# Start of a two-layer cross-attention kernel: order of the loads, one load for the constants, first values before the second keys, key stores from ScalarE

## The chip, the cores and the metric

One Trainium2 chip, all 8 cores, the same program on each. A batch of four sequences is split so that two cores share one sequence, each with its own half of the 512 latent rows. The metric is device time in microseconds (us) of the slowest core, as the median of several executions. Lower is better.

## The reference

Two attention layers follow each other. The change touches the beginning of the first one only; of the rest only its place behind it matters here.

```python
# layer 0: x = context (4, 1601, 512), latents (4, 512, 512), 16 heads of 32
h = concatenate([x, latents], axis=1)            # 2113 tokens
q = (latents @ q_w + q_b)
kv = (h @ kv_w + kv_b)                           # keys and values, interleaved
attn = softmax(where(mask, q . k / 32, -inf))
y = rmsnorm((attn . v) @ out_w + out_b + latents) * postnorm_w
y = gelu(y @ mlp_w1 + mlp_b1) @ mlp_w2 + mlp_b2 + latents
# layer 1: hidden = y, encoder = x, 32 heads of 16, 8 key heads
out = layernorm(gqa(y, x, mask) @ Wo + bo + y) * gamma + beta
```

All inputs are float32. The kernel keeps near float32 accuracy by splitting a number into a rounded high part and a low rest and multiplying in three products (high with high, high with low, low with high).

## The kernel before

`layer0_attention` writes one program for each engine, and all of them walk through the same list, `plan`, which `plan_layer0` makes. An engine handles the items that concern it, in the order of the list, and waits on semaphores for the others. So the list is the order of work on every engine. Its items ahead of the attention proper are:

- `K, g, c`: projection of the keys of head group g (four heads, 128 rows). For g = 0 the tokens come in five chunks of `hT` (`PR0`: 0, 400, 800, 1200, 1601, 2113), one plain float32 product from the raw weights (PE line 745). For g = 1 to 3 the tokens come in nine units of 256 (`TOK`), and each is a product in three parts from split weights `wks` and split tokens `tok` (36 matmuls for the three groups, PE line 732). ScalarE copies the result with its bias to SBUF (line 578), VectorE writes the low rest (line 656), and that second step frees the PSUM bank. The banks come from a ring of `NR` = 3 that the score products use too.
- `U, u`: unit u of the tokens is split, ScalarE writes the high part (line 589), GpSimd the low part (line 525).
- `F, g`: the key weights of group g are split, by ScalarE (line 582) and VectorE (line 661).
- `V, t`: values of token tile t, 12 matmuls (PE line 766) from `tok` and the split value weights `wvs`; VectorE adds the bias `bv` (line 647).
- `Q, 0`: the queries of the first group (ScalarE and VectorE as for K).
- `A, h, ...`: score products of heads 0 and 1 for their row maxima, from unit 5 on (`A_FROM`) strewn between the others (PE line 778, VectorE line 670). They need `stack(h)`, seven copies that SyncE (SP) issues (line 464) after `Q, 0`: three of queries, three of keys, one row block.
- `M, 0`: the maxima of head 0 are brought into rows (PE line 788, ScalarE line 594); the first attention step (PE line 803) waits for it.

The value weights are split ahead of the list, by ScalarE (line 558, four pieces) and VectorE (line 632, four pieces). Then, still ahead of the list, VectorE copies the identity (line 635) and computes the mask penalty in the partitions 96 to 127 (lines 637 to 640), for which it waits for the mask, `bv` and `tcol`.

All big loads are issued by SP in this order: key weights of group 0 (256 KB), chunk 0 of the tokens (800 KB), value weights (1024 KB), mask (200 KB), the other key weights (768 KB), chunks 1 to 3, the latents, the query weights. ScalarE issues nine loads of constants and biases first (lines 550 to 554), `bv` and `tcol` last.

The keys of groups 1 to 3 don't stay in SBUF: each piece lies in one of `KOUT` = 4 slots of the tile of the value weights, and SP stores it to `later_keys` in HBM (line 498, 27 stores). ScalarE waits before it writes a slot until the store of the piece four earlier has landed (`s_kout`). SP walks through the list too, so its stores and the 28 copies of `stack(0)` to `stack(3)` are issued in the order of the list.

Before, the order at the start of the list is `K00, U0, K01, U1, F1 to F3, V0, V1, K10, K20, K30, U2, K02, V2, V3, K11, K21, K31, U3, K03, ...` (`K01` is group 0, chunk 1; `K10` is group 1, unit 0). `Q, 0` stands in unit 4.

Of the kernel before, what the change touches and what calls it, by code (L numbers as in the profile page):

```python
# [46 lines left out]
L = LAT // SHARE  # L47
QT = L // P
S = 1601
# [3 lines left out]
A_FROM = 5  # L53
BIG = 1e30
# [43 lines left out]
LOWEST = -3e38  # L98
L1_SEMAPHORES = ["wo_in", "maskN_in", "bc_in", "stack_ones", "stack_zeros", "m_full", "a_full", "a_reduced",
# [237 lines left out]
def weight_slot(g):  # L337

    return (g + 3) % 4
# [14 lines left out]
def layer0_attention(nc, ctx, ios, keep, sem):  # L354
# [4 lines left out]
    def sb(name, shape, dt=F32):  # L359
        return ctx.enter_context(nc.sbuf_tensor("l0_" + name, shape, dt))  # L360
# [8 lines left out]
    tcol = sb("tcol", [P, 4])  # L369
# [26 lines left out]
    s_w, s_wv, s_c = (sem("l0_" + n) for n in ("w_in", "wv_in", "const_in"))  # L396
    s_tokens = [sem(f"l0_tokens_in{i}") for i in range(5)]
    s_bk_first, s_wk_first, s_wq_first, s_consts, s_scaled = (sem("l0_" + n) for n in ("bk_in", "wk_first_in", "wq_first_in", "consts_in", "bias_scaled"))
# [21 lines left out]
    to_dram = order([x for x in plan if x[0] == "K" and x[1]], "K")  # L420
# [41 lines left out]
    def _(sp):  # L462
# [9 lines left out]
        for i in range(1, 4):  # L472
            sp.dma_start(hT[:, :, PR0[i]:PR0[i + 1]], ios["ctxT"][:, :, PR0[i]:PR0[i + 1]]).then_inc(s_tokens[i], 16)
# [18 lines left out]
        for item in plan:  # L492

            if item in to_dram:
                _, g, u = item
                slot = to_dram[item] % KOUT
# [52 lines left out]
    def _(act):  # L549
        act.dma_start(keep["bk0"][:, :], ios["bk0"]).then_inc(s_bk_first, 16)  # L550
        for name in ("bq0", "ident", "sel", "b1", "bq1", "bk1"):
            act.dma_start(keep[name][:, :] if name != "sel" else sel[:, :, :], ios[name]).then_inc(s_consts, 16)
        act.dma_start(bv[:, :], ios["bv0"].partition_broadcast(P)).then_inc(s_c, 16)
        act.dma_start(tcol[96:128, :], ios["tcol"]).then_inc(s_c, 16)

        act.wait_ge(s_wv, 16)
        for ko in range(KO):
            act.activation(wvs[:, 0, ko, :], wv[:, ko, :], ACT.Copy).then_inc(s_whi, 1)
        act.wait_ge(s_bk_first, 16)
        for item in plan:  # L560

            if item[0] in "QKJ":
# [3 lines left out]
                if q and not g:  # L566
                    act.wait_ge(s_consts, 16 * 6)
# [16 lines left out]
            elif item[0] == "U":  # L584
                u, n = item[1], unit(item[1])
                act.wait_ge(s_tokens[chunk_of(u)], 16)
# [41 lines left out]
    def _(dve):  # L628
        dve.memset(ones[:, :], 1.0).then_inc(s_ones, 1)
        for ko in range(KO):  # L630
            dve.wait_ge(s_whi, ko + 1)
            dve.tensor_tensor(wvs[:, 1, ko, :], wv[:, ko, :], wvs[:, 0, ko, :].bitcast(F32), ALU.subtract)\
               .then_inc(s_wlo, 1)
        dve.wait_ge(s_consts, 16 * 6)
        dve.tensor_copy(keep["identR"][:, :], keep["ident"][:, :]).then_inc(s_scaled, 1)
        dve.wait_ge(s_c, 48)
        dve.tensor_scalar(pen[96:128, 0:S], mask[96:128, :], 0, -BIG, ALU.is_equal, ALU.mult).then_inc(s_pen, 1)
        dve.memset(pen[96:128, S:N0 + 1], 0.0).then_inc(s_pen, 1)
        dve.wait_ge(s_pen, 2)
        dve.tensor_scalar(qlast[96:128, :], pen[96:128, 0:L], 0.0, tcol[96:128, 2:3], ALU.mult, ALU.add).then_inc(s_last, 1)  # L640
        for item in plan:

            if item[0] == "V":
                n, t = va[item], item[1]
                r = rows(t, N0)
                dve.wait_ge(s_v, n)
                dve.tensor_tensor(V[0:r, t, :], psB[0:r, t % 4, :], bv[0:r, :], ALU.add).then_inc(s_vout, 1)
                if t < SLOTS:
                    dve.tensor_scalar(kst[96:128, t, :], pen[96:128, :], tcol[96:128, 0:1], tcol[96:128, 1:2],
                                      ALU.mult, ALU.add).then_inc(s_last, 1)  # L650
                if t == SLOTS:
                    dve.wait_ge(s_last, 1 + SLOTS)
# [62 lines left out]
    def _(pe):  # L715
        for item in plan:
# [18 lines left out]
            elif k in ("Q", "K"):  # L735
# [3 lines left out]
                if g:  # L739
                    pe.wait_ge(s_w, 16)  # L740
                else:
                    pe.wait_ge(s_wq_first if k == "Q" else s_wk_first, 16)
                    pe.wait_ge(s_tokens[4 if k == "Q" else item[2]], 16)
# [796 lines left out]
def two_layers(nc, ios):  # L1540
# [10 lines left out]
    with ExitStack() as outer:  # L1551
        def sb(stack, name, shape, dt=F32):
            return stack.enter_context(nc.sbuf_tensor(name, shape, dt))

        keep = {"ident": sb(outer, "ident", [P, P]), "sel": sb(outer, "sel", [P, 4, 32]),
                "identR": sb(outer, "identR", [P, P], F32R), "attnT": sb(outer, "attnT", [P, KO, L]),
                "hT": sb(outer, "hT", [P, KO, N0]),
                **{n: sb(outer, n, [P, w]) for n, w in (("b1", NF), ("bq1", KO), ("bk1", 1), ("bq0", KO), ("bk0", KO))},
                "proj": sb(outer, "proj", [P, 2 * N0 + 3 * L + D], F32R),

                **{n: sb(outer, n, [P, KO, D]) for n in ("tile_a", "tile_b", "tile_c")}}
        keep["k1"] = keep["proj"][:, 0:2 * N1].rearrange("p (a n) -> p a n", a=2)
# [16 lines left out]
def layout(inputs):  # L1579
# [29 lines left out]
    tcol = np.zeros((32, 4), np.float32)  # L1609
    tcol[2, 0] = 1  # L1610
    tcol[0:2, 1] = 1
    tcol[2, 2] = 1
# [4 lines left out]
    for half in range(4):  # L1617
        for d in range(D1):
            sel[32 * half + d, 1, D1 * (half % 2) + d] = 1
            sel[32 * half + D1 + d, 2, D1 * (half % 2) + d] = 1  # L1620
    shared = {
        "wq0": grouped(a["L0_xattn_q_w"]), "wk0": grouped(kvw[:, 0::2]), "wv0": ktiles(kvw[:, 1::2]),
        "bq0": cols(a["L0_xattn_q_b"]), "bk0": cols(kvb[0::2]), "bv0": np.ascontiguousarray(kvb[1::2]),
        "wo0": ktiles(a["L0_xattn_out_w"]), "ob0": a["L0_xattn_out_b"], "pw0": a["L0_xattn_postnorm_w"],
        "w1": np.ascontiguousarray(a["L0_xattn_mlp_w1"].reshape(KO, P, NF, P).transpose(2, 1, 0, 3).reshape(NF, P, D)),
        "b1": cols(a["L0_xattn_mlp_b1"]), "w2": np.ascontiguousarray(a["L0_xattn_mlp_w2"].reshape(NF, P, D)),
        "b2": a["L0_xattn_mlp_b2"],
        "wq1": ktiles(heads_apart(a["L1_xattn_Wq"])), "wk1": ktiles(a["L1_xattn_Wk"]), "wv1": ktiles(a["L1_xattn_Wv"]),
        "wo1": ktiles(by_half(a["L1_xattn_Wo"])), "bq1": cols(heads_apart(a["L1_xattn_bq"])), "bk1": cols(a["L1_xattn_bk"]),
        "bv1": a["L1_xattn_bv"], "bo1": a["L1_xattn_bo"], "gamma": a["L1_xattn_gamma"], "beta": a["L1_xattn_beta"],  # L1630
        "tcol": tcol, "sel": sel, "ident": np.eye(P, dtype=np.float32),
# [26 lines left out]
```

## Time and profile before

| what | us |
|---|---|
| three runs | 625.57, 638.28, 635.66 |
| their median | 635.66 |
| span of the profiled execution, slowest core (7) | 616.8 |
| spans of its eight cores | 602.6 to 616.8 |

The page of the profile gives the span of the profiled execution, from the first to the last instruction of a core, and no device time of that execution. What lies around the span is therefore known only as a difference: 8.8 us to the lowest run, 18.9 us to the median. In the rows, PE is the matmul engine and PEld its weight load, DVE is VectorE, ACT ScalarE, POOL GpSimd, SP SyncE; "SPq" and "ACTq" are DMAs that the engine issues. In a timeline each row is: start, length, engine, line, operation, what it writes and reads, shape, how many instructions are merged in the row, and in brackets how long the engine was idle before and what ended that. A float32 product that isn't in the rounded format shows as two records each, so the four products of a `K, 0, c` are "x8".

### The profile page before, as it was taken

The page shows a single profiled execution, that of the slowest core. Times are in us where ns is not written, and L with a number is a line of the kernel's source. Part 1 is how long each engine was busy: PE and PEld are TensorE (multiplying, and loading weights), DVE is VectorE, ACT ScalarE, POOL GpSimd, SP SyncE. Part 2 cuts the span into 40 slices and gives each one's busy share as a digit, 9 for nine tenths or more (in the row PEclk, how much of TensorE's full clock was granted, in tenths as well). Part 3 has the DMA queues.
Part 4 walks back from the last instruction along what each step waited for, and adds up shares of the span by engine and source line. Part 5 has one row for each costly group of instructions (what it writes and reads, how often), then busy time and mean ns, then how long its engine had stood idle before and what let it go on. Part 6 is the DMA issues. An engine that isn't in the chain of part 4 may idle for free. (4 is left out here: it accounts for less than half of the span.)

```text
span 616.8 us, 10011 instructions; the slowest of 8 cores (602.6 to 616.8 us)
## 1 busy us (share of the span) xinstructions
PE 555.2 (90%) x3568; PEld 351.8 (57%) x3568; DVE 387.5 (63%) x1029; ACT 299.9 (49%) x398; POOL 228.8 (37%) x132
## 2 busy tenths in 40 slices
PE   3399997699899999999968998899999999999993
PEld 1288896588566666655458997554444444444331
DVE  0464223255677778770358883778889889888645
ACT  1231120113465565565103233058888888889760
POOL 0121111102575565657000003086656546556301
PEclk9699999697999999999989999759999999999998
DMA  8921158621435435410493583470440431300000
GB/s 225 285 66 52 52 121 174 106 81 35 102 90 114 108 83 122 105 55 1 132 297 109 169 293 45 63 172 2 53 48 9 55 34 21 42 0 2 1 0 34
DMA packets 28815, 54.86 MB, mean 89 GB/s; under 512 B 6381, under 2 KB 18734, under 8 KB 26718
## 3 DMA queue, kind: packets, MB, share of 16 engines
q1 hardware_dynamic: 27566, 53.82, 36.9%
q10 hardware_dynamic: 1200, 0.41, 0.4%
q8 instruction: 28, 0.46, 0.3%
q14 instruction: 21, 0.17, 0.1%
HBM read 35.32 MB, written 7.02 MB: 69 GB/s over the span
## 5 line engine op out<-in xcount | busy, mean ns | idle before, releaser
L1382 DVE CUSTOM_DVE_ANT_0 tile_b<-l_psR,maskN 128x400 f32<-128x400 f32 (+1 forms) x256 | 133.2, 570 | 26.8 <-PE l_psR L1463 26.1
L1311 POOL TENSOR_TENSOR l_pt<-l_pt,l_maskT 128x1024 f32<-128x1024 f32 (+1 forms) x42 | 100.0, 2390 | 64.3 <-ACT l_pt L1337 64.3
L670 DVE TENSOR_REDUCE l_acc<-l_psR 128x1 f32<-128x424 f32 (+1 forms) x160 | 90.7, 591 | 29.4 <-PE l_psR L778 28.2
L619 ACT ACTIVATE l_pt<-l_psB 128x1024 f32<-128x1024 f32 x64 | 65.5, 1025 | 37.2 <-PE l_psB L803 37.0
L1463 PE MATMUL l_psR<-split_w,qst 64*128 64x400 f32 (+1 forms) x256 | 73.8, 461 | 2.8 <-DVE l_acc L1382 0.9
L1352 ACT ACTIVATE l_pt<-l_pt 128x1024 f32<-128x1024 f32 x64 | 67.2, 1057 | 13.0 <-DVE l_pt L1408 6.8
L778 PE MATMUL l_psR<-l_kst,l_qst 128*128 128x424 f32 (+1 forms) x160 | 57.7, 399 | 14.5 <-DVE tile_c L656 9.4
L1463 PEld LDWEIGHTS l_psR<-split_w,qst 64*128 64x128 f32 x256 | 35.4, 197 | 60.6 <-DVE l_acc L1382 45.9
L1509 PE MATMUL l_psO<-l_pt,V 128*32 128x512 f32 (+1 forms) x416 | 59.3, 604 | 0.8 <-ACT l_pt L1346 0.4
L525 POOL TENSOR_TENSOR l_tok<-hT,l_tok 128x1024 fp32r<-128x1024 f32 (+1 forms) x9 | 18.2, 2025 | 108.4 <-ACT l_tok L589 108.4
L578 ACT ACTIVATE tile_c<-l_psR,bk 128x256 fp32r<-128x256 f32 (+1 forms) x27 | 12.3, 457 | 86.0 <-PE l_psR L732 72.1
L542 POOL TENSOR_TENSOR l_chains<-l_pt 128x1024 f32<-128x1024 f32 x16 | 38.1, 2379 | 42.0 <-ACT l_pt L619 41.2
L766 PE MATMUL l_psB<-l_wvs,l_tok 128*128 128x512 f32 (+1 forms) x204 | 53.5, 418 | 0.0
L1491 PE MATMUL l_psB<-qst,split_w 64*128 64x512 f32 (+1 forms) x208 | 50.8, 426 | 0.3 <-ACT qst L1330 0.3
L803 PE MATMUL l_psB<-l_qst,l_kst 128*128 128x256 f32 (+1 forms) x272 | 48.4, 295 | 1.2 <-ACT l_pt L619 0.7
L542 POOL TENSOR_TENSOR tile_c<-l_pt 128x1024 f32<-128x1024 f32 x16 | 38.1, 2383 | 29.0 <-ACT l_pt L619 29.0
L1495 PE MATMUL l_psB<-l_maskP,identR 128*128 128x512 f32 x160 | 48.8, 427 | 0.0
L778 PEld LDWEIGHTS l_psR<-l_kst,l_qst 128*128 128x128 f32 x160 | 28.9, 195 | 33.3 <-DVE l_acc L670 14.0
L1346 ACT ACTIVATE l_pt<-l_psB 128x1024 f32<-128x1024 f32 x40 | 40.9, 1023 | 12.9 <-PE l_psB L1495 12.4
L766 PEld LDWEIGHTS l_psB<-l_wvs,l_tok 128*128 128x128 f32 (+1 forms) x204 | 40.2, 197 | 10.3 <-issue 0.7
L803 PEld LDWEIGHTS l_psB<-l_qst,l_kst 128*128 128x128 f32 (+1 forms) x272 | 41.1, 193 | 5.6 <-issue 3.8
L1337 ACT ACTIVATE l_pt<-l_psB 128x1024 f32<-128x1024 f32 (+1 forms) x42 | 42.8, 1018 | 1.4 <-PE l_psB L1491 1.2
(148 smaller groups left out, 827.6 us busy)
## 6 DMA issues: line engine op xcount, KB each, us to landing
l_kst<-l_later_keys SPq DMA_DIRECT2D x36, 264.1 KB, 4.6
mid_w<-in_w SPq DMA_DIRECT2D x32, 256.0 KB, 4.4
l_later_keys<-tile_c SPq DMA_DIRECT2D x24, 256.0 KB, 5.4
split_w<-proj SPq DMA_DIRECT2D x48, 100.1 KB, 3.7
l_kst<-proj SPq DMA_DIRECT2D x12, 264.1 KB, 3.8
hT<-in_ctxT SPq DMA_DIRECT2D x3, 800.0 KB, 21.2
l_qst<-proj SPq DMA_DIRECT2D x64, 32.0 KB, 2.3
tile_c<-in_wo SPq DMA_DIRECT2D x2, 1024.0 KB, 8.0
```

The lines of the kernel that those rows point to most:

```text
L542: pool.tensor_tensor(into, pt[:, (full - 1) % NPT0, :], pt[:, full % NPT0, :], ALU.add).then_inc(s_padd, 1)
L619: act.activation(pt[:, full % NPT0, :], score_banks(n), ACT.Exp, scale=1.0 / D0).then_inc(s_exp, 1)
L670: dve.tensor_reduce(acc[:, h % 2, qt, c:c + 1], psR[:, ring[item] % NR, 0:w], AX.X, ALU.max).then_inc(s_red, 1)
L766: mm = pe.matmul(psB[0:r, t % 4, :], tok[:, t // 2 % 2, a, ko, t % 2 * P:t % 2 * P + r], wvs[:, c, ko, :], start=(ko == 0 and a == c), sto ...
L778: pe.matmul(psM[:, 0:CH0[c + 1] - CH0[c]], qst[:, s, qt * P:(qt + 1) * P], kst[:, s, CH0[c]:CH0[c + 1]], start=True, stop=True).then_inc(s ...
L803: mm = pe.matmul(score_banks(n)[0:r, at:at + L], kst[:, s, kt * P:kt * P + r], qst[:, s, :], start=True, stop=True)
L1311: pool.tensor_tensor(probabilities(n, r), probabilities(n, r), mask_of(t, r), ALU.add).then_inc(s_padd, 1)
L1352: act.activation(probabilities(n, r), probabilities(n, r), ACT.Exp).then_inc(s_exp, 1)
L1382: dve.tensor_tensor_reduce(junk[:, n % 2, 0:hi - lo], bank(at)[:, 0:hi - lo], maskN[:, qt % QT, lo:hi], 1.0, -3e38, ALU.add, ALU.max, acc[ ...
L1463: pe.matmul(bank(item)[:, 0:CH1[c + 1] - CH1[c]], qst[half, s, qt * P:(qt + 1) * P], kst[half, p % KSLOTS, CH1[c]:CH1[c + 1]], start=True, ...
L1491: mm = pe.matmul(psB[0:r, 2 * (n % 2) + e, :], kst[half, p % KSLOTS, t * P:t * P + r], qst[half, s, :], start=True, stop=item not in by_pe ...
L1509: mm = pe.matmul(psO[32 * q:32 * q + 32, :], V1[0:r, x, kv, :], pt[0:r, n % NPT1, 512 * e:512 * e + 512], start=(x < 2), stop=(x >= T1 - 2 ...
```

## The change

- SP's loads come in the order: chunk 0 of the tokens in two halves, the value weights in two halves, the other key weights, chunk 1, mask, chunks 2 and 3, the latents, the query weights. Each half has its own semaphore. The key weights of group 0 are issued by ScalarE as its first DMA.
- The small constants (identity, `sel`, `b1`, the biases, `tcol`) are one tile, one array and one load; `bv` keeps its own load, with its own semaphore. So ScalarE issues three loads at the start.
- The list begins `K00, U0, I, F1 to F3, U1, V0, V1, K10, K20, K30, U2, K01, V2, V3, K11, K21, K31, U3, K02, ...`; `I` is the split of the value weights, now an item. `K03` and `K04` both stand in unit 3; `Q, 0` stays in unit 4. The PE waits in `K00` for each half of chunk 0.
- VectorE's identity copy and penalty come after the addition of `V, 1` (`PEN_AT` - 1), and the four row blocks of the keys (line 649) after `V, 2` to `V, 5`.
- The 27 key stores are issued by ScalarE. A store is issued when ScalarE comes to the next item of groups 1 to 3, before it waits for that item's product, and it waits for VectorE's low rest of the piece stored. The last one is issued at `M, 0`. SP issues only the stacks.

```diff
-    keys = [("K", 0, c) for c in FIRST_CHUNKS[2:]] + [("Q", 0)]
-    first = [("K", 0, 0), ("U", 0), ("K", 0, 1)]
+    keys = [("K", 0, c) for c in FIRST_CHUNKS[1:]] + [("Q", 0)]
+    first = [("K", 0, 0), ("U", 0), ("I",)]
...
-        first += [("U", u + 1)] * (u + 1 < units)
         if u == 0:
             first += [("F", g) for g in range(1, H0 // 4)]
-        if u >= 1:
-            first += keys[:1]
-            keys = keys[1:]
+        first += [("U", u + 1)] * (u + 1 < units)
+        share = KEYS_AT.get(u, 0)
+        first += keys[:share]
+        keys = keys[share:]
...
-        sp.dma_start(wk[:, weight_slot(0), :], ios["wk0"][:, 0, :]).then_inc(s_wk_first, 16)
-        sp.dma_start(hT[:, :, PR0[0]:PR0[1]], ios["ctxT"][:, :, PR0[0]:PR0[1]]).then_inc(s_tokens[0], 16)
-        sp.dma_start(wv[:, :, :], ios["wv0"]).then_inc(s_wv, 16)
+        for ko in range(0, KO, 2):
+            sp.dma_start(hT[:, ko:ko + 2, PR0[0]:PR0[1]], ios["ctxT"][:, ko:ko + 2, PR0[0]:PR0[1]]).then_inc(s_early[ko // 2], 16)
+        for ko in range(0, KO, 2):
+            sp.dma_start(wv[:, ko:ko + 2, :], ios["wv0"][:, ko:ko + 2, :]).then_inc(s_wv[ko // 2], 16)
+        sp.dma_start(wk[:, 0:3, :], ios["wk0"][:, 1:4, :]).then_inc(s_wk_later, 16)
+        sp.dma_start(hT[:, :, PR0[1]:PR0[2]], ios["ctxT"][:, :, PR0[1]:PR0[2]]).then_inc(s_tokens[1], 16)
         sp.dma_start(mask[96:128, :], ios["mask"].partition_broadcast(32)).then_inc(s_c, 16)
-        sp.dma_start(wk[:, 0:3, :], ios["wk0"][:, 1:4, :]).then_inc(s_wk_later, 16)
...
-        for item in plan:
-
-            if item in to_dram:
...
-                sp.wait_ge(s_split, kq[item])
-                sp.dma_start(later_keys[g - 1, :, :, u * TOK:u * TOK + unit(u)],
-                             wv[:, slot, :].rearrange("p (a n) -> p a n", a=2)[:, :, 0:unit(u)]).then_inc(s_kout[slot], 16)
-            elif item == ("Q", 0):
-                for h in range(4):
-                    stack(h)
+        for h in range(4):
+            stack(h)
...
+        act.dma_start(wk[:, weight_slot(0), :], ios["wk0"][:, 0, :]).then_inc(s_wk_first, 16)
+        act.dma_start(keep["consts"][:, :], ios["consts"]).then_inc(s_consts, 16)
+        act.dma_start(bv[:, :], ios["bv0"].partition_broadcast(P)).then_inc(s_bv, 16)
+
+        def keys_out(item):
+
+            _, g, u = item
+            slot = to_dram[item] % KOUT
+            act.wait_ge(s_split, kq[item])
+            act.dma_start(later_keys[g - 1, :, :, u * TOK:u * TOK + unit(u)],
+                          wv[:, slot, :].rearrange("p (a n) -> p a n", a=2)[:, :, 0:unit(u)]).then_inc(s_kout[slot], 16)
+
+        sent = 0
         for item in plan:
+
+            if item[0] in "KM" and sent < to_dram.get(item, len(to_dram) + 1) - 1:
+                if item in to_dram or item[0] == "M":
+                    keys_out(stored[sent])
+                    sent += 1
+
+            if item[0] == "I":
+                for ko in range(KO):
+                    act.wait_ge(s_wv[ko // 2], 16)
+                    act.activation(wvs[:, 0, ko, :], wv[:, ko, :], ACT.Copy).then_inc(s_whi, 1)
...
                 for ko in range(KO):
+                    if item == ("K", 0, 0) and ko % 2 == 0:
+                        pe.wait_ge(s_early[ko // 2], 16)
                     mm = pe.matmul(psM[:, 0:hi - lo], w[:, weight_slot(g), ko * P:(ko + 1) * P], hT[:, ko, lo:hi],
```

## Rows read from the trace of the kernel before

**Rows 1.** Spans and granted clock of the cores
```profile
core 4: 602.6 us, clock 0.958
...
core 7: 616.8 us, clock 0.944
```

**Rows 2.** Timeline of PE, core 7, up to 56 us
```profile
10.10 5.50 PE L745 MATMUL l_psR<-hT,tile_b 128*128 128x400 f32 x8 [10.10 <-DMA hT<-in_ctxT]
24.92 4.92 PE L745 MATMUL l_psR<-hT,tile_b 128*128 128x400 f32 x8 [9.32 <-DMA hT<-in_ctxT]
29.38 5.94 PE L766 MATMUL l_psB<-l_wvs,l_tok 128*128 128x512 f32 x24
35.16 4.89 PE L732 MATMUL l_psR<-l_tok,l_wks 128*128 128x256 f32 x36
40.21 3.50 PE L745 MATMUL l_psR<-hT,tile_b 128*128 128x400 f32 x8 [0.17 <-DVE tile_c L656]
...
53.34 2.85 PE L745 MATMUL l_psR<-hT,tile_b 128*128 128x401 f32 x8
```

**Rows 3.** Timeline of PE, core 7, 113 to 119 us
```profile
113.41 0.72 PE L778 MATMUL l_psR<-l_kst,l_qst 128*128 128x424 f32 x1 [9.41 <-DVE tile_c L656]
113.93 4.67 PE L766 MATMUL l_psB<-l_wvs,l_tok 128*128 128x512 f32 x12
118.44 0.36 PE L778 MATMUL l_psR<-l_kst,l_qst 128*128 128x424 f32 x1
```

**Rows 4.** Timelines of ACT and SP, core 7, 83 to 116 us
```profile
112.36 0.47 ACT L578 ACTIVATE tile_c<-l_psR,bk 128x256 fp32r<-128x256 f32 x1 [12.25 <-DMA l_later_keys<-tile_c]
...
83.10 1.86 SPq L464 DMA_DIRECT2D l_qst<-proj  x3
...
106.60 9.39 SPq L498 DMA_DIRECT2D l_later_keys<-tile_c  x6
```

**Rows 5.** Stretches of core 7: busy time of each engine, PEclk, DMA share, GB/s
```profile
10.00:25.00 15.00, 5.58 (x9) 2.63 (x9) 6.14 (x8) 3.62 (x6) 2.17 (x1) 0.79 0.99 283
...
45.00:100.00 55.00, 55.00 (x301) 46.47 (x299) 19.39 (x32) 11.62 (x20) 8.77 (x4) 0.97 0.37 88
```

**Rows 6.** Timelines of ACT, POOL and DVE, core 7, 14 to 34 us
```profile
14.55 2.19 ACT L558 ACTIVATE l_wvs<-tile_c 128x512 fp32r<-128x512 f32 x4 [6.20 <-DMA tile_c<-in_wv]
16.65 0.57 ACT L578 ACTIVATE proj<-l_psR,bk 128x400 fp32r<-128x400 f32 x1
17.12 1.05 ACT L589 ACTIVATE l_tok<-hT 128x1024 fp32r<-128x1024 f32 x1
...
18.25 2.17 POOL L525 TENSOR_TENSOR l_tok<-hT,l_tok 128x1024 fp32r<-128x1024 f32 x1 [17.00 <-ACT l_tok L589]
31.51 2.22 POOL L525 TENSOR_TENSOR l_tok<-hT,l_tok 128x1024 fp32r<-128x1024 f32 x1 [11.08 <-ACT l_tok L589]
...
15.21 2.50 DVE L632 TENSOR_TENSOR l_wvs<-tile_c,l_wvs 128x512 fp32r<-128x512 f32 x4 [14.33 <-ACT l_wvs L558]
...
23.10 0.99 DVE L637 TENSOR_SCALAR l_V<-l_V 32x1601 f32<-32x1601 int32 x1 [2.59 <-DMA l_tcol<-in_tcol]
...
31.98 3.50 DVE L661 TENSOR_TENSOR l_wks<-tile_b,l_wks 128x512 fp32r<-128x512 f32 x3 [0.83 <-ACT l_wks L582]
```

**Rows 7.** Source line 498, the key stores: issue time and landing
```profile
L498 SPq DMA_DIRECT2D l_later_keys<-tile_c x27: 513/513/1782, 40.2 to 145.8; - x27
...
DMA to landing us min/median/max: 2.1/4.7/9.3
```

**Rows 8.** Timeline of core 7 around the first maxima, 144 to 147 us
```profile
145.52 0.29 DVE L656 SCALAR_TENSOR_TENSOR tile_c<-l_psR,bk,tile_c 128x65 fp32r<-128x65 f32 x1 [0.75 <-ACT tile_c L578]
145.54 0.38 ACT L594 ACTIVATE l_qst<-l_psR 2x256 fp32r<-2x256 f32 x1
...
145.97 1.22 PE L803 MATMUL l_psB<-l_qst,l_kst 128*128 128x256 f32 x4 [0.47 <-ACT l_qst L594]
```

**Rows 9.** SP's issues at the start of core 7 (timeline)
```profile
3.62 10.08 SPq L473 DMA_DIRECT2D hT<-in_ctxT  x3
```

More of the change, by code:

```diff
@@ L53 @@
 A_FROM = 5
+KEYS_AT = {1: 1, 2: 1, 3: 2, 4: 1}
+PEN_AT = 2
 BIG = 1e30
@@ L98 @@
 LOWEST = -3e38
+CONST_AT, CONSTS = {}, 0
+for name, w in (("ident", P), ("sel", 128), ("b1", NF), ("bq1", KO), ("bk1", 1), ("bq0", KO), ("bk0", KO), ("tcol", 4)):
+    CONST_AT[name] = (CONSTS, w)
+    CONSTS += w
 L1_SEMAPHORES = ["wo_in", "maskN_in", "bc_in", "stack_ones", "stack_zeros", "m_full", "a_full", "a_reduced",
@@ L368, in layer0_attention @@
     k1 = keep["k1"]
-    tcol = sb("tcol", [P, 4])
+    tcol = keep["tcol"]
     kst = sb("kst", [P, SLOTS, N0 + 1], F32R)
@@ L394, in layer0_attention @@
     psB, psO = ps("psB", [P, 4, 512]), ps("psO", [P, 512])
-    s_w, s_wv, s_c = (sem("l0_" + n) for n in ("w_in", "wv_in", "const_in"))
+    s_w, s_c = (sem("l0_" + n) for n in ("w_in", "mask_in"))
+    s_wv, s_early = ([sem(f"l0_{n}{i}") for i in range(2)] for n in ("wv_in", "first_tokens_in"))
     s_tokens = [sem(f"l0_tokens_in{i}") for i in range(5)]
-    s_bk_first, s_wk_first, s_wq_first, s_consts, s_scaled = (sem("l0_" + n) for n in ("bk_in", "wk_first_in", "wq_first_in", "consts_in", "bias_scaled"))
+    s_bv, s_wk_first, s_wq_first, s_consts, s_scaled = (sem("l0_" + n) for n in ("bv_in", "wk_first_in", "wq_first_in", "consts_in", "identity_rounded"))
     s_wo_mid, s_wkv_mid, s_x_mid = sem("mid_wo_in"), sem("mid_wkv1_in"), sem("mid_x_in")
@@ L419, in layer0_attention @@
     kq = order(plan, "Q", "K", "J")
-    to_dram = order([x for x in plan if x[0] == "K" and x[1]], "K")
+    stored = [x for x in plan if x[0] == "K" and x[1]]
+    to_dram = order(stored, "K")
     va = order(plan, "V")
@@ L565, in _ @@
                 act.wait_ge(s_m, m_uses[item])
-                if q and not g:
-                    act.wait_ge(s_consts, 16 * 6)
+                if not g:
+                    act.wait_ge(s_consts, 16)
                 if g and q:
@@ L585, in _ @@
                 u, n = item[1], unit(item[1])
-                act.wait_ge(s_tokens[chunk_of(u)], 16)
+                if u:
+                    act.wait_ge(s_tokens[chunk_of(u)], 16)
+                else:
+                    for half in range(2):
+                        act.wait_ge(s_early[half], 16)
                 if u >= 2:
@@ L629, in _ @@
         dve.memset(ones[:, :], 1.0).then_inc(s_ones, 1)
[L630 to L640, printed above, removed]
-        for item in plan:
-            if item[0] == "V":
+        for item in plan:
+            if item[0] == "I":
+                for ko in range(KO):
+                    dve.wait_ge(s_whi, ko + 1)
+                    dve.tensor_tensor(wvs[:, 1, ko, :], wv[:, ko, :], wvs[:, 0, ko, :].bitcast(F32), ALU.subtract)\
+                       .then_inc(s_wlo, 1)
+            elif item[0] == "V":
                 n, t = va[item], item[1]
@@ L646, in _ @@
                 dve.wait_ge(s_v, n)
+                if t == 0:
+                    dve.wait_ge(s_bv, 16)
+                if t == PEN_AT + SLOTS:
+                    dve.wait_ge(s_last, 1 + SLOTS)
                 dve.tensor_tensor(V[0:r, t, :], psB[0:r, t % 4, :], bv[0:r, :], ALU.add).then_inc(s_vout, 1)
-                if t < SLOTS:
-                    dve.tensor_scalar(kst[96:128, t, :], pen[96:128, :], tcol[96:128, 0:1], tcol[96:128, 1:2],
+                if t == PEN_AT - 1:
+                    dve.wait_ge(s_consts, 16)
+                    dve.tensor_copy(keep["identR"][:, :], keep["ident"]).then_inc(s_scaled, 1)
+                    dve.wait_ge(s_c, 16)
+                    dve.tensor_scalar(pen[96:128, 0:S], mask[96:128, :], 0, -BIG, ALU.is_equal, ALU.mult).then_inc(s_pen, 1)
+                    dve.memset(pen[96:128, S:N0 + 1], 0.0).then_inc(s_pen, 1)
+                    dve.wait_ge(s_pen, 2)
+                    dve.tensor_scalar(qlast[96:128, :], pen[96:128, 0:L], 0.0, tcol[96:128, 2:3], ALU.mult, ALU.add).then_inc(s_last, 1)
+                if PEN_AT <= t < PEN_AT + SLOTS:
+                    dve.tensor_scalar(kst[96:128, t - PEN_AT, :], pen[96:128, :], tcol[96:128, 0:1], tcol[96:128, 1:2],
                                       ALU.mult, ALU.add).then_inc(s_last, 1)
-                if t == SLOTS:
-                    dve.wait_ge(s_last, 1 + SLOTS)
             elif item[0] in "QKJ":
@@ L1553, in sb @@
             return stack.enter_context(nc.sbuf_tensor(name, shape, dt))
-        keep = {"ident": sb(outer, "ident", [P, P]), "sel": sb(outer, "sel", [P, 4, 32]),
+        consts = sb(outer, "consts", [P, CONSTS])
+        keep = {"consts": consts, **{n: consts[:, at:at + w] for n, (at, w) in CONST_AT.items()},
                 "identR": sb(outer, "identR", [P, P], F32R), "attnT": sb(outer, "attnT", [P, KO, L]),
                 "hT": sb(outer, "hT", [P, KO, N0]),
-                **{n: sb(outer, n, [P, w]) for n, w in (("b1", NF), ("bq1", KO), ("bk1", 1), ("bq0", KO), ("bk0", KO))},
                 "proj": sb(outer, "proj", [P, 2 * N0 + 3 * L + D], F32R),
                 **{n: sb(outer, n, [P, KO, D]) for n in ("tile_a", "tile_b", "tile_c")}}
+        keep["sel"] = keep["sel"].rearrange("p (a n) -> p a n", n=32)
         keep["k1"] = keep["proj"][:, 0:2 * N1].rearrange("p (a n) -> p a n", a=2)
@@ L1608, in layout @@
     x, masks = a["x"], a["mask_Bx1xSxS2_ff0"]
[L1609 to L1612, printed above, removed]
+    tcol = np.zeros((P, 4), np.float32)
+    tcol[98, 0] = 1
+    tcol[96:98, 1] = 1
+    tcol[98, 2] = 1
     sel = np.zeros((P, 4, 32), np.float32)
```

27 lines of the change are left out of this document (10 added, 17 removed).

## The prediction

> **What bounds the kernel now.** I read the spans of the cores first. Core 7 ends last, at 616.8 us with a granted clock of 0.944; core 4 ends at 602.6 us [rows 1]. So I work on core 7. The page has no device time for this execution: the median of the runs shown, 635.66 us, lies 18.9 us over the span and the lowest run, 625.57, lies 8.8 over it. I make the sum against the span and add 18.9; if the changed kernel's runs sit like the lowest one here, the result is some 10 us lower, and the range holds that.
>
> Next the stretches. From 45 to 100 us PE is busy for all of 55.00 us [rows 5], while VectorE has 19.39 and ScalarE 11.62. So ahead of the attention PE is the bound wherever it doesn't stand still, and a microsecond of standing still there is one of the total. Then the timeline of PE, for where it stands still. It shows two holes:
>
> - 9.32 us ahead of the second keys. `K00` ends at 15.6, `K01` starts at 24.92, when chunk 1 of the tokens lands [rows 2]. The values behind it need only chunk 0 and the value weights: the token split of unit 0 is over at 18.25 + 2.17 = 20.4 and the last weight rest at 15.21 + 2.50 = 17.7 [rows 6]. The order of the list makes the hole, not missing data.
> - 9.41 us at 104 to 113.41, put down to VectorE's rest of a key piece, that is, to a PSUM bank of the ring [rows 3]. One step back: ScalarE stood 12.25 us until a key store had landed [rows 4]. One more: SP issued the 28 copies of the stacks from 83.10 to 106.6, and six stores only behind them [rows 4]. A store lands a median 4.7 us after its issue [rows 7]; so it isn't the transfer but the place in SP's queue.
>
> Both holes also cost clock. `K01` took 4.92 us, the same eight records later 2.85 (401 columns) [rows 2]; the 12 matmuls of a value tile took 4.67 us behind the second hole, half of the 24 in 5.94 is 2.97, and the score product in front of them 0.72 against 0.36 [rows 3].
>
> **The opening.** Chunk 0 now comes first on SP's queue, in halves; I keep 10.1 us for its second half, the start of `K00` now [rows 2], since the key weights have only changed queues. The first half of `K00` then lies ahead of 10.1, and half of its 5.50 us is left: end at 12.9 instead of 15.6. ScalarE, with 3 DMA issues for 9, copies it (0.57), splits unit 0 (1.05) [rows 6] and is at 14.6. POOL makes the low part until about 16.9 (2.17). The value weights land at 14.55 as now, for as much lies ahead of them; ScalarE's four pieces (2.19) run from 14.6 to 16.8.
>
> VectorE's four rests take 2.50 alone [rows 6], which would end at 17.8. But POOL now works at the same time. Where the trace has such a meeting, the three weight rests took 3.50 us, begun inside POOL's split of 31.51 to 33.73, against 3 x 0.63 = 1.9 alone: the first rest ends only when POOL has [rows 6]. So I let the rests begin at 16.9: the first at 17.5, the last at 19.4, and the values, which take them piece by piece, start at 17.5.
>
> The Trainium skill, SBUF — State Buffer, section "SBUF: two separate sides", calls this port pair of VectorE and GpSimd an exclusive lock: whoever starts first holds it for a whole instruction and the other blocks. By that rule the new order, which puts POOL's split beside the rests, loses these 0.6 us (17.5 against 16.9 for the low part alone); without it the sum would be 0.6 us better. The rows above agree with the lock.
>
> From the start of the values to the start of the next key chunk PE took 40.21 - 29.38 = 10.83 us [rows 2], all the same instructions as in the new order (`V0, V1, K10, K20, K30`). PE will have stood for 4.6 us before, less than the 9.32, and I charge a cold clock as behind the second hole, 1.7. So `K01` starts at 30.0. With 2.85 for it, `V2` starts at 32.9. At that point the new order has done what the old one has at 40.21, where `K02` starts. The opening gains 7.3 us.
>
> What hides what in it: chunk 1 is needed at 30.0 by PE, and for `V2` by way of ScalarE (1.05) and POOL (2.2), so by 29.6 at latest; it landed at 24.9 and now has 800 + 1024 + 768 = 2592 KB ahead of it on SP's queue, where there were 256 + 200 more. The identity and the penalty move behind `V1` on VectorE, and wait for the mask, now behind chunk 1, say 25.5. From there 0.99 for the first step [rows 6] and about as much for the others, a stay behind POOL's unit 1 included, gives 27.5 to 29.6, and then the rest of `K10`, which frees the bank of `K01`. That is just in time; if it is late, up to 2 us go. Bounds of the opening: 4.5 (all of these late, a colder clock) and 10 (chunk 0 lands 2 us earlier, warm clock).
>
> **The key stores.** The stacks leave SP at the same place of the list, and no store is behind them. A slot is written again four pieces later; the store of a piece leaves one piece later than its rest, so most of a unit (40.21 to 53.34, 13 us [rows 2]) lies between, against a slowest landing of 9.3 [rows 7]. The hole goes: 9.41 + (4.67 - 2.97) + (0.72 - 0.36) = 11.5 us. Bounds: 9.4 and 11.5.
>
> The price stands on ScalarE: 27 issues. Each is 0.51 us (the most 1.78) on SP [rows 7], and each waits for VectorE's rest of the piece before. Behind the waiting issue stands the copy of the next piece, and PE waits for that through the ring. Between two pieces PE needs 4.89 / 3 = 1.6 us in a burst [rows 2], and 0.36 more where a score product lies between [rows 3]. The chain of copy 0.47, rest 0.48, two hand-overs of 0.1 and an issue of 0.51 is 1.7: hidden beside a score product, 0.1 late in a burst, which the 5.9 us of the values behind it cover. I take 0.4 us in all; bounds 0 and 11 (12 pieces among the scores at 1.78: 2.9 against 2.0 each, 0.9 x 12). The one place without cover is `M0`: ScalarE there waits for the last rest, over at 145.81, and issues 0.51 before it copies the maxima, now done at 145.92 [rows 8], on which the first attention step waits: 0.8 us later.
>
> **Sum.** 7.3 + 11.5 - 0.4 - 0.8 = 17.6 us. Span 616.8 - 17.6 = 599.2; with 18.9 that is 618.1 us, 2.8% less. Behind the start nothing is changed, and I let the gain go through whole. About 2%, 12.7 us, is what a measurement of this kernel can tell from no change.
>
> **Rivals.**
>
> 1. The opening's hole comes back one step later, at `K01` or `V2`. For it: the DMA engines are 0.99 busy from 10 to 25 us [rows 5], and chunk 1, the mask, POOL and VectorE meet within 3 us. Against: fewer bytes lie ahead of chunk 1. If `V2` starts at 38, 2.2 instead of 7.3 are left: 623.2, within 2%.
> 2. The stores weren't what held: they share the DMA engines with the stacks' copies, and slots stay occupied. For it: landings up to 9.3 us. Against: the six late stores came out as soon as SP was free [rows 4]. Then 7.3 - 1.2 = 6.1 is left: 629.6, within 2%. The Trainium skill, DMA: Bandwidth & Descriptors, section "Issuing engines are not separate DMA queues", speaks for this: another issuing engine saves only the time of issuing, not of moving. Here the time of issuing, 23.5 us of SP, is the larger part.
> 3. Slower: a DMA issue on ScalarE blocks when its queue is full, and with it every copy behind it. SP shows such issues: three token loads took 10.08 us [rows 9], 3.4 each. At 3.4 the 12 pieces among the scores cost 4.5 - 2.0 = 2.5 us each, 30 in all, and `M0` 3.7 for 0.8: 618.1 + 30 + 3 = 651. It ends slower than before from some 2 us an issue on. Against: the stores are a median of 0.51 on SP with the same descriptors.
>
> **Chances.** The forecast 0.75, rival 1 0.12, rival 2 0.08, rival 3 0.05. The forecast's own range is 614 to 624. Faster by over 2% 0.75; within 2% 0.20 (rivals 1 and 2); slower 0.05. For the range I go down to 604, the lowest run less 21.5 (10 and 11.5), and up to 630, which takes in rivals 1 and 2.
>
> **What would show it.** Right: values directly behind `K00` at 17 to 18 us, no idle time over 1 us at `K01`; no ScalarE wait on `later_keys`, no idle time of PE between the first unit with scores and `M0`; the first attention step near 129 instead of 145.97. Wrong: PE idle behind `K30`, VectorE waiting for the mask past 28 us, ScalarE's issues well over 0.5 us, or an unchanged end with an earlier attention, which would mean that the gain is given back behind it.

## The result, and the profile after

| | changed kernel | kernel before | ratio, 95% interval |
|---|---|---|---|
| first measurement | 601.13 us | 634.32 us | 0.959, 0.957 to 0.961 |
| again, second chip | 599.35 us | 629.10 us | 0.955, 0.947 to 0.962 |
| again, third chip | 599.57 us | 614.91 us | 0.976, 0.973 to 0.980 |

The change makes the kernel faster on each chip, and the changed kernel needs 599 to 601 us on all three. What differs is the kernel before: on the second chip all its eleven executions have two or more cores at a granted clock near 0.90, on the third none has, and its first times (626 to 638 us) look like those of the second. So the ratio to hold the prediction against is that of the third chip: 2.4% less, 15 us; all working below is made from executions without such cores.

The span of the profiled execution went from 616.8 to 599.5 us. The slowest core is now core 0, core 7 is among the fastest:

```profile
core 0: 599.5 us, clock 0.968
...
core 7: 588.6 us, clock 0.965
```

The timeline of PE on core 0 answers to [rows 2]:

```profile
9.33 3.01 PE L771 MATMUL l_psR<-hT,tile_b 128*128 128x400 f32 x4 [9.33 <-DMA hT<-in_ctxT]
13.51 3.03 PE L771 MATMUL l_psR<-hT,tile_b 128*128 128x400 f32 x4 [1.18 <-DMA hT<-in_ctxT]
21.07 7.86 PE L792 MATMUL l_psB<-l_wvs,l_tok 128*128 128x512 f32 x24 [4.53 <-DVE l_wvs L653]
28.77 4.47 PE L755 MATMUL l_psR<-l_tok,l_wks 128*128 128x256 f32 x36
33.08 2.85 PE L771 MATMUL l_psR<-hT,tile_b 128*128 128x400 f32 x8
35.46 5.94 PE L792 MATMUL l_psB<-l_wvs,l_tok 128*128 128x512 f32 x24
```

The rows show the new order (values, keys of groups 1 to 3, then `K01`), the second half of chunk 0 landing 4.2 us behind the first, and a hole of 4.53 us ahead of the values where there was one of 9.32 ahead of `K01`. Behind 21.07 PE of this core stands still no more until 94 us. The first values are slow (7.86 us for 5.94), as the first work behind a hole was in [rows 3]. The same timeline of core 7:

```profile
8.11 4.53 PE L771 MATMUL l_psR<-hT,tile_b 128*128 128x400 f32 x8 [8.11 <-DMA hT<-in_ctxT]
17.18 7.32 PE L792 MATMUL l_psB<-l_wvs,l_tok 128*128 128x512 f32 x24 [4.53 <-DVE l_wvs L653]
24.33 4.48 PE L755 MATMUL l_psR<-l_tok,l_wks 128*128 128x256 f32 x36
28.65 2.85 PE L771 MATMUL l_psR<-hT,tile_b 128*128 128x400 f32 x8
```

There both halves were in time for `K00` to run without a stop, and everything is 4 us earlier. The first values are slow here too, and the granted clock over their slow part, 17.2 to 21.3 us, was 0.60 of full speed. The landing of chunk 0 sets the opening, and it differs by core.

What holds the values for 4.53 us stands in the timelines of ACT, POOL and DVE of core 0, as in [rows 6]:

```profile
16.58 0.59 ACT L592 ACTIVATE proj<-l_psR,consts 128x400 fp32r<-128x400 f32 x1 [5.25 <-PE l_psR L771]
17.07 1.05 ACT L607 ACTIVATE l_tok<-hT 128x1024 fp32r<-128x1024 f32 x1
18.02 2.18 ACT L574 ACTIVATE l_wvs<-tile_c 128x512 fp32r<-128x512 f32 x4
...
18.20 2.18 POOL L526 TENSOR_TENSOR l_tok<-hT,l_tok 128x1024 fp32r<-128x1024 f32 x1 [16.95 <-ACT l_tok L607]
...
18.68 4.06 DVE L653 TENSOR_TENSOR l_wvs<-tile_c,l_wvs 128x512 fp32r<-128x512 f32 x4 [0.83 <-ACT l_wvs L574]
```

ScalarE waits 5.25 us for `K00`, to 16.58, although the tokens that it splits next are there from 13.5 (the value weights aren't: their halves land at 17.0 and 18.7 on this core). Then copy, token split and POOL's low part follow each other. VectorE's first rest, begun at 18.68, ends only at 20.93, behind POOL at 20.38. The four rests took 4.06 us for 2.50. The hole is 4.53 us on every core.

The second hole is gone. From 92 to 128 us PE of core 0 is busy 34.19 of 36.00 us. Of the rest 0.66 us stands at 94, and 1.15 belongs to the wait of 1.50 that ends at 128.35:

```profile
92.00:128.00 36.00, 34.19 (x222) 30.39 (x220) 18.49 (x42) 6.56 (x15) 2.89 (x2) 1.00 0.47 125
```

The source line of the stores, as in [rows 7]: the issues cost ScalarE 0.52 us each, the stores land in 3.0 us, and nobody waits for them.

```profile
L560 ACTq DMA_DIRECT2D l_later_keys<-tile_c x27: 520/521/587, 32.3 to 127.4; - x27
...
DMA to landing us min/median/max: 2.1/3.0/5.9
```

The timeline around the first maxima, as in [rows 8]: the last store is issued between the last rest and the copy of the maxima.

```profile
127.04 0.29 DVE L679 SCALAR_TENSOR_TENSOR tile_c<-l_psR,consts,tile_c 128x65 fp32r<-128x65 f32 x1 [0.75 <-ACT tile_c L592]
...
127.36 0.52 ACTq L560 DMA_DIRECT2D l_later_keys<-tile_c  x1
...
127.92 0.38 ACT L612 ACTIVATE l_qst<-l_psR 2x256 fp32r<-2x256 f32 x1 [0.92 <-DVE tile_c L679]
128.35 1.22 PE L829 MATMUL l_psB<-l_qst,l_kst 128*128 128x256 f32 x4 [1.50 <-ACT l_qst L612]
```

### The profile page after: what moved, and what is told of

It reads as the page before. It is cut to its first block and busy times, and to the rows that moved or that the text cites. A ratio compares the mean times of both kernels' runs of the same rounds, so it can differ in the third digit from the quotient of the medians.

```text
span 599.5 us, 10013 instructions; the slowest of 8 cores (587.7 to 599.5 us)
## 1 busy us (share of the span) xinstructions
PE 549.3 (92%) x3568; PEld 346.3 (58%) x3568; DVE 385.8 (64%) x1029; ACT 299.7 (50%) x398; POOL 229.8 (38%) x132
## 5 line engine op out<-in xcount | busy, mean ns | idle before, releaser
L1408 DVE CUSTOM_DVE_ANT_0 tile_b<-l_psR,maskN 128x400 f32<-128x400 f32 (+1 forms) x256 | 133.3, 570 | 26.9 <-PE l_psR L1489 26.4
L792 PE MATMUL l_psB<-l_wvs,l_tok 128*128 128x512 f32 (+1 forms) x204 | 52.1, 410 | 4.5 <-DVE l_wvs L653 4.5
L592 ACT ACTIVATE tile_c<-l_psR,consts 128x256 fp32r<-128x256 f32 (+1 forms) x27 | 12.3, 457 | 77.2 <-PE l_psR L755 73.9
L543 POOL TENSOR_TENSOR tile_c<-l_pt 128x1024 f32<-128x1024 f32 x16 | 39.0, 2438 | 27.2 <-ACT l_pt L637 27.2
```

The source lines that it names most:

```text
L543: pool.tensor_tensor(into, pt[:, (full - 1) % NPT0, :], pt[:, full % NPT0, :], ALU.add).then_inc(s_padd, 1)
L792: mm = pe.matmul(psB[0:r, t % 4, :], tok[:, t // 2 % 2, a, ko, t % 2 * P:t % 2 * P + r], wvs[:, c, ko, :], start=(ko == 0 and a == c), sto ...
L1408: dve.tensor_tensor_reduce(junk[:, n % 2, 0:hi - lo], bank(at)[:, 0:hi - lo], maskN[:, qt % QT, lo:hi], 1.0, -3e38, ALU.add, ALU.max, acc[ ...
```

## The experiments

The experiments ran on four chips, each beside the kernel before. Only ratios from one chip stand beside each other without care: the first four experiments are from one, the next four from the second chip of the result. The marks in the table below are means over the eight cores of a profiled execution.

**Before once more.** No edit. Expected:

> The kernel before once more, for the span of each core beside its time. After the change the time lies 1.9 us over the longest span (601.39 over 599.5). If the profiled execution of before is like its timed ones, time less longest span is about 2 us here too, and the longest spans lie near 624; then the holes in the timed executions are longer than the 9.3 and 9.4 us of the profiled one, or something behind the start is. Rival: what lies around the span is 9 us in before and has shrunk with the change; then spans stay at 617 with times of 626.

Measured: ratio 1.002 (0.999 to 1.006). Its profiled execution took 617.96 us with a longest span of 616.2, and in the others too the time lies about 2 us over the longest span. The rival, 9 us around the span, fell. The longest spans here were 608 to 616, as in the first trace, not the 624 that I expected: this chip showed times of 610 to 618, where the first measurement had 626 and more.

**The stores alone.** The kernel before, with this edit:

```diff
-        for item in plan:
...
+        for h in range(4):
+            stack(h)
...
+            if item[0] in "KM" and sent < to_dram.get(item, len(to_dram) + 1) - 1:
+                if item in to_dram or item[0] == "M":
+                    keys_out(stored[sent])
+                    sent += 1
```

> The kernel before with the key stores issued from ScalarE, list and loads as before. Theory of two holes: the idle time of PE of 7 to 10 us near 104 us is gone on every core, the first attention step starts 10 to 12 us earlier than in before, ratio to before near 0.981 (12 us). Rival (the whole gain comes from the opening, the stores' hole is filled by another wait, such as the stacks' copies): ratio 0.995 or more. Rival (the store is the larger part, with what varies in before): ratio below 0.972.

Measured: 0.985 (0.980 to 0.991). The hole near 104 us is gone on every core, and the first attention step starts at 131.3 us for 141.0. The waits of PE on the slowest core from 90 to 135 us, as the view of waits lists them (us in total, times, the longest):

```profile
PE l_psB L809 <- ACT l_qst L600: 1.5, 1, 1.5
PE l_psR L738 <- DVE tile_c L662: 0.7, 1, 0.7
```

So the place in SP's queue was the cause, and rival 2 of the prediction fell. The hand-over at `M0` is there already: it is the wait of 1.5 us.

**The opening alone.** The changed kernel with the stores back on SP, in the list's order (the edit above, reversed).

> The changed kernel with the key stores issued from SP again, in the order of the list; loads, constants and list as changed. Theory of two holes: the values start at 15 to 21 us as in the changed kernel, the hole in the ring near 95 us is back with 7 to 10 us, ratio to before 0.988 to 0.992 (5 to 7 us). Rival (the stores' hole depends on how late the opening ends): no hole over 3 us, and a ratio near that of the changed kernel, 0.96. The two parts alone should add up to the 0.041 of the whole.

Measured: 0.996 (0.993 to 1.000), less than half of what was expected. The first values start at 18.5 us for 27.2, the first attention step at 135.7 for 141.0, and the hole is back. PE and ACT of its slowest core:

```profile
106.33 0.72 PE L799 MATMUL l_psR<-l_kst,l_qst 128*128 128x424 f32 x1 [8.10 <-DVE tile_c L674]
...
105.28 0.47 ACT L587 ACTIVATE tile_c<-l_psR,consts 128x256 fp32r<-128x256 f32 x1 [10.95 <-DMA l_later_keys<-tile_c]
```

The chain of [rows 3, 4] again, at 106 us for 113. Over the cores the hole is 7.1 to 10.1 us, where the traces of before have 7.0 to 10.3. So the two holes don't hang together. Of the 5.3 us at the first attention step, 4.0 are left in the mean of the spans and some 2.3 in the time. The two parts make 0.019 of the time, not the 0.041 that I expected of them: that number came from the longer times of before in the first measurement. The opening's own edits (order of the list, order of the loads, halves, one load of constants, later penalty) weren't run one by one, so which of them gives how much isn't shown.

**The tokens and weights split ahead of the first keys.** The changed kernel with

```diff
-    first = [("K", 0, 0), ("U", 0), ("I",)]
+    first = [("U", 0), ("I",), ("K", 0, 0)]
```

> The changed kernel with the list beginning U0, I, K00: ScalarE splits the tokens of unit 0 and the value weights before it copies the first keys, so that it does not wait for PE's K00. Theory (the values wait for a chain that begins with the end of K00: copy 0.6, split 1.05, POOL 2.2, first rest 0.6): PE's idle time of 4.53 us ahead of the values shrinks to under 2 us on every core, and the time falls by 2.5 to 4 us, to about 598. Rival (the value weights land too late for it): the idle time stays over 3.5 us with ScalarE waiting for the weights, and the time stays at 600 to 601.

Measured: 0.974 (0.970 to 0.978), 597.5 us, some 2 us under the changed kernel on other chips; as ratios the two (0.974 and 0.976) can't be told apart. The hole ahead of the values is 2.0 to 3.7 us on the eight cores: smaller than 4.53 everywhere, but not under 2. The chain from `K00`'s end was one cause; POOL's split ahead of VectorE's rests, still there (they took 4.05 or 4.06 us again on six cores), is another.

**The changed kernel on the second chip.** No edit.

> The changed kernel beside the kernel before on the chip of this call, for the ratio. The stores alone gave 0.985 and the opening alone 0.996. Theory (the two parts add up): 0.976 to 0.984, with the mean of the eight cores' spans 13 to 16 us under that of before. Rival (together they give more than alone, since the first measurement of the change gave 0.959): below 0.965.

Measured: 0.955 (0.947 to 0.962). By the letter the rival is met, but not for its reason: the changed kernel has 599.35 us as ever, and the kernel before the longer one that the result tells of. I took the question to another chip, below.

**The last store behind the maxima.** The kernel with the splits ahead of the first keys, and

```diff
-                if item in to_dram or item[0] == "M":
+                if item in to_dram:
...
                 act.activation(qst[96:98, item[1] % SLOTS, :], psM[96:98, 0:L], ACT.Copy).then_inc(s_rows, 1)
+                if item[1] == 0:
+                    keys_out(stored[-1])
```

> The kernel with U0, I, K00 at the start of the list, and the last key store issued after ScalarE has copied the maxima of head 0. Theory (the last store stood before the copy): PE's idle time ahead of the first attention step, 1.50 us in the changed kernel, falls to about 0.5 on every core, and the time is 1 us under that of the kernel with U0, I, K00 alone, 3.5 to 4.5 under the changed kernel. Rival (PE waits for the maxima's own chain): it stays at 1.5.

Measured: 598.26 us beside 599.35 for the changed kernel on the same chip (ratios 0.951, 0.943 to 0.960, and 0.955); the 1 us alone can't be told from that. The step itself can. PE of core 0:

```profile
120.11 1.22 PE L831 MATMUL l_psB<-l_qst,l_kst 128*128 128x256 f32 x4 [0.47 <-ACT l_qst L612]
```

The idle time is 0.47 us again, as in [rows 8], for 1.50; on the eight cores it is 0.47 or 0.61, as in before. The last store did stand in the way, and cost 0.9 to 1.0 us.

**The first token split by VectorE.** The changed kernel, with the low part of unit 0 taken from GpSimd:

```diff
+            if item == ("U", 0):
+                dve.wait_ge(s_thi, 1)
+                dve.tensor_tensor(tok[:, 0, 1, :, 0:TOK], hT[:, :, 0:TOK], tok[:, 0, 0, :, 0:TOK].bitcast(F32), ALU.subtract).then_inc(s_tlo, 1)
...
+                if u == 0:
+                    continue
```

> The changed kernel with the low part of token unit 0 made by VectorE instead of GpSimd. Theory (VectorE's weight rests are held until GpSimd's split ends): the four rests take 2.5 us together instead of 4.06, the low part some 1.1 us on VectorE, PE's idle time ahead of the values falls from 4.53 to about 3.5 us, and the time by about 1 us or less. Rival (the rests are slow for another reason, loads in flight or the two-input form): they take 4 us again and the values start later by 1 us.

The timelines of DVE and PE on core 0:

```profile
13.57 1.22 DVE L654 TENSOR_TENSOR l_tok<-hT,l_tok 128x1024 fp32r<-128x1024 f32 x1 [0.31 <-ACT l_tok L609]
14.72 2.49 DVE L660 TENSOR_TENSOR l_wvs<-tile_c,l_wvs 128x512 fp32r<-128x512 f32 x4
...
15.55 8.47 PE L799 MATMUL l_psB<-l_wvs,l_tok 128*128 128x512 f32 x24 [3.59 <-DVE l_wvs L660]
```

With GpSimd at rest the four rests take 2.49 us for 4.06, and the hole is 3.59 us for 4.53 on every core, as expected. It was GpSimd that held them. In the time it doesn't show: 600.33 beside 599.35, intervals 0.952 to 0.959 and 0.947 to 0.962.

**All of it.** The three edits (splits first, last store behind the maxima, first token split by VectorE), and a small activation behind ScalarE's three issues:

```diff
+        act.wait_ge(s_ones, 1)
+        act.activation(warm[:, :], ones[:, 0:1], ACT.Copy)
```

> All at once: U0, I, K00 at the start of the list, the low part of unit 0 by VectorE, the last store after the maxima's copy, and a small activation right after ScalarE's three issues, so that the table is loaded before the first tokens land. Theory: the 1.28 us of table load leave the way from the tokens to the values, and the steps add: PE's idle time ahead of the values under 1.5 us, 0.5 ahead of the first attention step, 5 to 7 us under the changed kernel, ratio to before near 0.968. Rival (the value weights' landing is the next bound): ScalarE waits for the weights, idle time over 2 us, no more than 1 us under the kernel with the last store moved.

PE, ACT and DVE of core 5:

```profile
8.47 4.83 PE L783 MATMUL l_psR<-hT,tile_b 128*128 128x400 f32 x8 [8.47 <-DMA hT<-in_ctxT]
...
13.27 5.70 PE L804 MATMUL l_psB<-l_wvs,l_tok 128*128 128x512 f32 x24
...
10.20 1.06 ACT L612 ACTIVATE l_tok<-hT 128x1024 fp32r<-128x1024 f32 x1 [6.56 <-DMA hT<-in_ctxT]
11.76 2.44 ACT L579 ACTIVATE l_wvs<-tile_c 128x512 fp32r<-128x512 f32 x4 [0.50 <-DMA tile_c<-in_wv]
...
12.44 2.58 DVE L665 TENSOR_TENSOR l_wvs<-tile_c,l_wvs 128x512 fp32r<-128x512 f32 x4
```

On this core the values follow `K00` without a hole, and they run in 5.70 us, so the slow first values go as well; they do on six of the eight cores. On the other seven 0.4 to 2.2 us of the hole stay. ScalarE now waits 0.5 to 2.1 us for the value weights on every core, which is the wait that the rival named. Measured: 596.11 us, 3.2 under the changed kernel on the same chip. The ratios (0.950, 0.943 to 0.956, and 0.955) don't tell the two apart, but the mean spans of the cores do: 587.2 to 590.0 us in its six executions, 592.3 to 593.6 in the six of the changed kernel. The first attention step starts at 120.2 us for 124.9. It is the fastest version here, with less than the 5 to 7 us expected.

**Three on another chip.** The kernel before, and the two parts alone, without further edits.

> The kernel before once more, for the trace of cores with a granted clock near 0.90, which its timed executions show on one of two chips so far (longest spans 621 to 632 there, 608 to 616 on the other, where no undisturbed run has such a core). If one is caught: theory of a clock that falls behind the holes has the missing share of the clock in the stretches behind 25 and 113 us; rival has it spread over the attention of both layers, where the change touches nothing. Without such a core: spans of 600 to 616 as before.

> The kernel before with the key stores issued from ScalarE, on the chip of this call. If this is a chip where before has cores near 0.90: theory that the hole at 104 us brings that state, no such cores here and a ratio near 0.965; theory that the opening's hole brings it, such cores here and a ratio near 0.985. On a chip without: 0.985 as measured.

> The changed kernel with the key stores issued from SP, on the chip of this call. If before has cores near 0.90 here: theory that the hole at 104 us brings that state, such cores here too and a ratio near 0.99; theory that the opening's hole does, none and a ratio near 0.975. On a chip without: 0.992 to 0.996.

Measured: before 1.001 (0.997 to 1.006), the stores 0.987 (0.981 to 0.992), the opening 0.996 (0.993 to 1.000). The kernel before took 614 us here, as in the first experiments, so what made it 629 on the second chip stayed open. The two parts have the ratios of the first experiments.

**The changed kernel on a third chip.** No edit.

> The changed kernel once more, for a ratio on a chip where before has no cores near a granted clock of 0.90. There the stores alone gave 0.985 and 0.987, the opening alone 0.996. Theory (the parts add up, and the rest of the 0.955 to 0.959 measured so far belongs to cores of before at the lower clock): 0.974 to 0.982, near 600 us against 614. Rival (the two parts give more together than alone): 0.965 or less with before at 614. If before has such cores here again: 0.955, and nothing new.

Measured: 0.976 (0.973 to 0.980), 599.57 us beside 614.91. As the theory had it.

The marks, means over the cores in us:

| kernel | first values | first attention step | middle stage | end | slowest core |
|---|---|---|---|---|---|
| before, the trace that the prediction read | 27.6 | 143.4 | 84.6 | 609.6 | 616.8 |
| before (two executions) | 27.2, 26.9 | 141.0, 140.8 | 84.6, 84.3 | 607.0, 606.5 | 616.2, 614.3 |
| stores alone (two) | 27.6, 26.2 | 131.3, 129.8 | 83.6, 84.7 | 597.3, 596.3 | 601.0, 606.4 |
| opening alone (two) | 18.5, 17.5 | 135.7, 134.6 | 85.5, 85.7 | 603.0, 602.1 | 608.1, 607.0 |
| changed (three) | 18.8, 17.6, 17.6 | 126.0, 124.9, 125.4 | 85.7, 86.3, 87.4 | 593.4, 593.3, 594.4 | 599.5, 599.8, 597.6 |
| all of it | 14.8 | 120.2 | 86.8 | 590.0 | 593.0 |

The middle stage runs from the end of the first attention to the first score products of the second layer. Up to the first attention step the two parts add: 9.7 to 11.0 and 5.3 to 6.2, together 15 to 17, against 15 to 16 of the whole. At the end 12 to 14 of it are left in the mean. The middle stage loses 1 to 3 us. The loss goes with the opening: alone it has 4.0 and 4.4 us left at the end, of 5.3 and 6.2, while the stores alone keep 9.7 and 10.2 of 9.7 and 11.0.

## Why the prediction was right, and where it was not

The direction was right, and the size nearly so: 17.6 us (2.8%) less forecast, 15 us (2.4%) less on the third chip. The span of the slowest core, 599.5 us, is almost the 599.2 of the sum, and that is in part luck. Up to `V2` core 0 gained 4.7 us (35.46 for the 40.21 of `K02`), where the sum has 7.3. From there to the first attention step it gained 12.9 (92.89 us for 105.76), where the sum has 10.3, and the granted clock over that stretch rose from 0.92 to 1.00. These two misses cancelled. Two other steps missed as well: what is lost behind the start, and what lies around the span.

- **The two holes as causes.** Right. Each part alone takes away its own hole and leaves the other, and each hole's gain stands alone up to the first attention step.
- **The key stores**, 11.5 less 0.4 and 0.8. Right: 9.7 and 11.0 us at the first attention step, for 10.3. ScalarE issues in 0.52 us and doesn't hold PE; the only idle time that the issues bring is at `M0`, 0.9 to 1.0 us for 0.8. The Trainium skill, DMA: Bandwidth & Descriptors, section "Issuing engines are not separate DMA queues", says that another issuing engine saves only the time of issuing. That agrees: the stores had stood behind 23.5 us of issuing on SP. Rivals 2 and 3 fell: in the changed kernel and with the stores alone no issue took over 0.59 us.
- **The opening**, 7.3. Where the new order would stand was worked out well, in the mean over the cores of the three traces of the changed kernel. The second half of chunk 0, put at 10.1, lands at 11.5, 10.5 and 10.1. The hole of 4.6 is 4.53, the slow first values cost 1.9 to 2.2 us for the 1.7 charged, and `V2`, put at 32.9, starts at 33.1, 32.0 and 32.3. What failed is the other end of the difference: the 40.21 at which `K02` starts is core 7's, one of the latest, and the mean of its execution is 38.6, that of the two later traces 38.1 and 37.8. So the opening alone gives the mean core 5.3 to 6.2 us at the first attention step. On the slowest core "I keep 10.1 us for its second half" failed too: on core 0 it landed at 13.5, 3.4 us later. `K01` and `V2` weren't held by chunk 1, the mask or VectorE: rival 1, as put, fell.
- **The lock of GpSimd and VectorE.** Right: the rests waited for POOL's split on every core, and ran in 2.49 us without it. The first rest ends 0.55 us behind POOL, for the 0.6 that I had. The Trainium skill, SBUF — State Buffer, section "SBUF: two separate sides", states this lock, and the experiment with VectorE's split agrees. The 0.94 us that this experiment takes off PE's wait are not the price of the lock alone, as VectorE also makes the low part in 1.22 us where POOL took 2.18.
- **"Behind the start nothing is changed, and I let the gain go through whole."** This failed. The middle stage grew from 84.3 to 84.6 us to 85.7 to 87.4. It begins with a wait of VectorE for a small load that SP issues together with the first weights of the stage. The views of waits over that moment, of core 7 of before and then of core 0 of the changed kernel (us in total, times, the longest), have both, VectorE's and then TensorE's behind it:

```profile
DVE mid_xo L998 <- DMA mid_b<-in_b: 8.0, 1, 8.0
...
PE mid_psV L1100 <- DVE x L1018: 4.4, 1, 4.4
...
DVE mid_xo L1024 <- DMA mid_b<-in_b: 11.3, 1, 11.3
...
PE mid_psV L1126 <- DVE x L1044: 7.7, 1, 7.7
```

  Single cores differ much (core 7 of the changed kernel has 1.6 us). In the mean over the cores PE's wait went from 3.1, 3.6 and 3.3 us in the three traces of before to 4.7, 4.9 and 5.3 in those of the changed kernel. That the cores now come to this stage closer together, and so load at the same time, would be a reason, but the traces speak against it. With the stores alone the cores come together more closely than in before (the eight arrivals, each counted from its core's start, have a standard deviation of 1.5 and 2.0 us, for 2.3 to 3.2), and the wait is 2.9 and 3.8. With the opening alone they come as far apart as before (2.5 and 2.6), and the wait is 4.6 and 4.3. So the longer wait goes with the opening; why stays open.
- **"What lies around the span", 18.9.** This failed: it is 1.9 us here, and 1.8 to 3.6 in every execution of either kernel that was timed together with its spans. So the profiled execution of before must have been a quicker one than the timed ones beside it. The page gave a span alone, and I took the difference for a fixed cost. So the 618.1 and the range stand too high: 601.13 lies 2.9 us under the range's low end, 604. With 1.9 for 18.9, the sum gives 601.1.
- **Whether the parts add.** The means of the cores do: over all executions that the ratios use, the mean span falls by 8.6 and 9.7 us with the stores, by 3.2 and 3.1 with the opening, and by 12.7 with both on the third chip. In the time the whole gives 15 us and the two parts alone 9 and 2.3. The ratios of the parts multiply to 0.982, with some 0.007 to either side (an estimate from their intervals), against 0.973 to 0.980 for the whole, so it isn't shown that the whole gives more than its parts. The slowest core lies 6.2 us over the mean in before (64 executions) and 5.0 in the changed kernel (16), so it adds about 1 us; the few profiled executions of the table show more than that.

## What to carry to other kernels

A queue that is issued in the order of a list makes everything behind a long run of issues wait: 28 copies of 0.8 us kept the stores back, and a buffer of four slots turned that into a hole on TensorE. Look one step behind the engine that the wait names, to the time at which the DMA was issued. Take the start of a difference from the mean over the cores too, and not from the slowest core alone: on core 7 it was 1.6 us late. And a profiled span stands for the times beside it only if the execution's own time says so.

## What was not expected

- The kernel before took 614 to 615 us on three chips, 629 on one and 634 in the first measurement, the changed kernel 599 to 601 on each that it ran on. Whether the change evens it out, and by which of its parts, stays open.
- ScalarE's table load, 1.28 us, was placed behind the wait for the first data, not at the start: on core 0 of the changed kernel it runs at 10.05, when the constants land, and in the kernel with the splits first at 13.15 (core 4), on the way from the tokens to the values.
- The halves of chunk 0 landed 1.7 to 5.4 us apart on the cores of the nine traces with the new loads, though SP issued them within 1 us. SP's loads of the start landed in the order of their issue on all of these cores.
